# A gated convolution layer with the depthwise 3x3 taps moved into small TensorE tiles

### What does this kernel compute?

```
def _L1_conv_ref(x, w_in, w_dw, fft_mask, w_out):      # x is group-normalized
    y = einsum('oc,bchw->bohw', w_in, x)               # 48 -> 288 channels
    # 8x8 patches: rfft2, times a mask per channel, irfft2
    y = patches(y); y = irfft2(rfft2(y) * fft_mask); y = unpatch(y)
    y = conv_general_dilated(y, w_dw, (1, 1), padding=1, feature_group_count=288)   # depthwise 3x3
    x1, x2 = split(y, 2, axis=1)                       # 144 channels each
    g = gelu(x1, approximate=False) * x2
    return einsum('oc,bchw->bohw', w_out, g)           # 144 -> 48

x = x + L0(gn(x)); x = x + L1(gn(x)); x = x + L2(gn(x)); x = x + L3(gn(x))
```

### What does the change do?

The 288 channels are grouped anew: 64 channels (E, 32 of each half of the gate), 112 rows (D, 48 and 48 with 16 rows of padding) and 128 channels (A, 64 of each half). All 9 taps of A and E are done on TensorE, all 9 of D on VectorE. A is worked in 64x64 tiles of the array: two row halves (the two halves of the gate, each to a PSUM bank of its own) by two column halves (two quarters of the strip), in two batches. E is worked in 32x32 tiles, two of rows by four of columns, in one batch. VectorE's links for D cover 4 rows (1024 elements) instead of 2. The projection has three products a quarter instead of two. A step has 16 slots and works on three strips: front, taps, and projection with residual. `xt` is doubled, and loads and stores all go through SyncE's queue. The core of the diff:

```diff
     S1 = S + 1
+    U = S // 2
     NC = 304
-    LO, M = (0, 96, 192), (96, 96, 112)
-    PE_TAPS = (4, 4, 3)
-    SLOTS = 20
-    CHAIN = NQ * sum(9 - t - 1 for t in PE_TAPS)
+    LO, M, MZ = (0, 64, 176), (64, 112, 128), (WIDE, 112, 128)
+    E, D, A = 0, 1, 2
     HI = slice(64, 112)
+    HALF = 2 * QPX
+    LINKS = 18
+
+    CONV = {3: (0, 0, 3), 4: (0, 3, 5), 5: (0, 5, 7), 6: (0, 7, 9), 8: (1, 0, 3), 9: (1, 3, 5), 10: (1, 5, 7), 11: (1, 7, 9),
+            13: (2, 0, 3), 14: (2, 3, 6), 15: (2, 6, 9)}
+    CHAIN = (0, 0, 0, 1, 1, 1, 1, 1, 2, 3, 1, 0, 1, 1, 3, 2)
...
+        xt = [sb(f"xt{i}", [WIDE, NT, 128]) for i in range(2)]
         x, xr, out = sb("x", [CP, SROWS, WP]), sb("xr", [CP, SROWS, WP]), sb("out", [CP, SROWS, WP])
         win, w = sb("win", [CP, NC]), sb("w", [WIDE, NC])
         fold = sb("fold", [CP, 128])
-        dwc = sb("dwc", [112, 3, 9])
-        diag = sb("diag", [112, sum(PE_TAPS), 112])
+        dwc = sb("dwc", [128, 3, 9])
+        diag_e, diag_a = sb("diag_e", [64, 9, 32]), sb("diag_a", [128, 9, 64])
         mask40, mask = sb("mask40", [40, NC]), sb("mask", [128, NC])
-        wo1, wo2 = sb("wo1", [96, WIDE]), sb("wo2", [112, WIDE])
+        wo = sb("wo", [128, 7, WIDE])
         ys = [sb(f"ys{i}", [128, NC]) for i in range(2)]
         ym = [sb(f"ym{i}", [128, NC]) for i in range(2)]
-        z = [[sb(f"z{i}{g}", [112, SROWS + 2, WP]) for g in range(3)] for i in range(2)]
-        zero = sb("zero", [112, 2, WP])
-        acc = [[sb(f"acc{i}{g}", [112, QPX]) for g in range(3)] for i in range(2)]
-        ga, gc = sb("ga", [96, QPX]), sb("gc", [112, QPX])
-        g1 = [sb(f"g1{i}", [96, QPX]) for i in range(2)]
-        g2 = [sb(f"g2{i}", [112, QPX]) for i in range(2)]
+        z = [[sb(f"z{i}{g}", [M[g], SROWS + 2, WP]) for g in range(3)] for i in range(2)]
+        acc = sb("acc", [112, 2, HALF])
+        ga = sb("ga", [128, QPX])
+        g_a = [sb(f"g_a{i}", [128, QPX]) for i in range(2)]
+        g_e = sb("g_e", [128, QPX])
+        g_d = sb("g_d", [112, 2, HALF])
         p_in, p_f, p_y = pb("p_in"), pb("p_f"), pb("p_y")
         p_z = [pb(f"p_z{g}") for g in range(3)]
         p_conv = [pb(f"p_conv{i}") for i in range(2)]
...
         def pipeline(eng, begin, step):
-
             n0 = b * S1 + 2
             begin(n0)
-            step(n0, 0, True, True, False)
-            with eng.Fori(0, S // 2) as u:
-                step(n0 + u * 2 + 1, 1, False, True, True)
-                step(n0 + u * 2 + 2, 0, False, True, True)
-            step(n0 + S1, 1, False, False, True)
+            step(n0, 0, True, False, False, True)
+            step(n0 + 1, 1, True, True, False, True)
+            with eng.Fori(0, U - 1) as u:
+                step(n0 + u * 2 + 2, 0, True, True, True, True)
+                step(n0 + u * 2 + 3, 1, True, True, True, True)
+            step(n0 + S, 0, True, True, True, False)
+            step(n0 + S + 1, 1, False, True, True, False)
+            step(n0 + S + 2, 0, False, False, True, False)
...
+                def spectrum(n, k):
+                    pe.wait_ge(in_copied, n * NT + (k + 1))
+                    pe.wait_ge(masked, n * NT + k)
+                    pe.matmul(p_f[:, 0:NC], env.c("dft"), ys[k % 2][:], start=True, stop=True).then_inc(f_ready, 1)
+
+                def inverse(n, k):
+                    pe.wait_ge(masked, n * NT + (k + 1))
+                    if k % 4 == 0:
+                        pe.wait_ge(z_copied, n * 12 + 3 * (k // 4))
+                    for g in range(3):
+                        mm = pe.matmul(p_z[g][0:MZ[g], k % 4 * 128:k % 4 * 128 + 128], ym[k % 2][:, LO[g]:LO[g] + MZ[g]],
+                                       env.c("idft"), start=True, stop=True)
+                    mm.then_inc(inv_ready, 1)
+
+                def taps(m, zs, batch, lo, hi):
+
+
+                    g, size, diag = (A, 64, diag_a) if batch < 2 else (E, 32, diag_e)
+                    if lo == 0:
+                        pe.wait_ge(mul_ready, m * 5 + (-2, 1, 2)[batch])
+                        pe.sem_inc(turn, 1)
+                    for k in range(lo, hi):
+                        dy, dx = divmod(k, 3)
+                        for r in range(2):
+                            for c in range(128 // size):
+                                q = c + (2 * batch if batch < 2 else 0)
+                                mm = pe.matmul(p_conv[r][size * c:size * (c + 1), :], diag[size * r:size * (r + 1), k, :],
+                                               zs[g][size * r:size * (r + 1), QROWS * q + dy:QROWS * (q + 1) + dy, dx:dx + W],
+                                               start=(k == 0), stop=(k == 8))
+                    if hi == 9:
+                        mm.then_inc(conv_ready, 1)
+
+                def step(n, par, front, mid, back, more):
+                    m, o = n - 1, n - 2
+                    for t in range(NT):
+                        if front:
 
                             if t == 0:
                                 pe.wait_ge(xt_ready, n + 1)
                             pe.wait_ge(in_copied, n * NT + t)
+                            pe.matmul(p_in[:, 0:NC], xt[par][:, t, :], w[:], start=True, stop=True).then_inc(in_ready, 1)
+                        if front and t >= 1:
+                            spectrum(n, t - 1)
+                        if mid and t == 0:
+                            spectrum(m, NT - 1)
+                        if front and t >= 2:
+                            inverse(n, t - 2)
+                        if mid and t < 2:
+                            inverse(m, NT - 2 + t)
+                        if back and 3 <= t < 3 + NQ:
+
+                            q = t - 3
+                            pe.wait_ge(mul_ready, m * 5)
+                            pe.wait_ge(res_ready, o * NQ + q)
+                            pe.matmul(p_y[0:WIDE, :], wo[:, q % 2, :], g_a[q // 2][:], start=True, stop=False)
+                            pe.matmul(p_y[0:WIDE, :], wo[:, 2 + q, :], g_e[:], start=False, stop=False)
+                            pe.matmul(p_y[0:WIDE, :], wo[0:112, 6, :], g_d[:, q // 2, q % 2 * QPX:(q % 2 + 1) * QPX], start=False, stop=True).then_inc(y_ready, 1)
+                        if mid and t == 3:
+                            pe.wait_ge(z_copied, n * 12)
+                            pe.wait_ge(zrow_ready, n * 3)
+                        if mid and t in CONV:
+                            taps(m, z[1 - par], *CONV[t])
                 pipeline(pe, begin, step)
...
+                def copy_z(n, zs, j):
+                    act.wait_ge(inv_ready, n * NT + (4 * j + 4))
+                    if j == 0:
+                        act.wait_ge(conv_ready, (n - 1) * 3)
+                        act.wait_ge(chain, (n - 1) * LINKS)
+                    for g in range(3):
+                        act.activation(zs[g][:, 2:2 + SROWS, 1 + 64 * j:65 + 64 * j].rearrange("p y (t x) -> p t y x", x=16),
+                                       p_z[g][0:M[g], :].rearrange("p (t y x) -> p t y x", y=SROWS, x=16), ACT.Copy).then_inc(z_copied, 1)
+                def begin(n0):
+                    tokens(n0, 0)
+                def step(n, par, front, mid, back, more):
+                    m, o = n - 1, n - 2
+                    for t in range(NT):
+                        if front:
+                            act.wait_ge(in_ready, n * NT + (t + 1))
+                            act.wait_ge(f_ready, n * NT + (t - 1))
+                            act.activation(ys[t % 2][:], p_in[:, 0:NC], ACT.Copy).then_inc(in_copied, 1)
+                        if mid and t == 2:
+                            copy_z(m, z[1 - par], 3)
+                        if front and t in (6, 10, 14):
+                            copy_z(n, z[par], t // 4 - 1)
+                        if front and t == 3:
                             act.wait_ge(z_copied, n * 12)
+                            act.wait_ge(conv_ready, m * 3)
+                            act.wait_ge(chain, m * LINKS)
+                            if mid:
+                                for g in range(3):
+                                    act.activation(z[par][g][:, 0:2, :], z[1 - par][g][:, SROWS:SROWS + 2, :], ACT.Copy).then_inc(zrow_ready, 1)
+                            else:
+                                act.sem_inc(zrow_ready, 3)
+                        if more and t == 11:
+                            tokens(n + 1, 1 - par)
+                        if mid and t in (7, 12):
+                            h = t // 12
+                            act.wait_ge(conv_ready, m * 3 + (h + 1))
+                            act.wait_ge(mul_ready, m * 5 + (1 if h else -2))
+                            act.activation(ga[:], p_conv[0][:], ACT.Gelu).then_inc(gelu_ready, 1)
+                        if back and t == 0:
+                            act.wait_ge(conv_ready, m * 3)
+                            act.wait_ge(mul_ready, m * 5 - 3)
```

(202 more changed lines are left out.)

19 lines of the change are left out of this document (9 added, 10 removed).

### What did one profiled run look like?

The page is one execution under the profiler, slowest core; times in us unless marked ns, Lnnn a source line. Parts: engine busy times, 40 slices in busy tenths (PEclk is TensorE's granted clock), DMA queues, the critical chain, the costliest instruction groups (busy, mean ns, idle before and its releaser), DMA issues. The chain is left out here.

```text
span 33634.8 us, 387027 instructions
## 1 busy us (share of the span) xinstructions
PE 26936.1 (80%) x121076; PEld 17799.9 (53%) x121076; DVE 19521.7 (58%) x30088; ACT 7269.4 (22%) x13627; POOL 10044.0 (30%) x8836
## 2 busy tenths in 40 slices
PE   2998998766779989666779988767789987767799
PEld 2774446454544446455544454545544464545577
DVE  4337885454558875444468864545578855555433
ACT  1332221121222221122222211212222211111122
POOL 0000000366650000566620001666600003877300
PEclk9999997877789998777789988877899978888899
DMA  2110002433320004333310014333300025545433
GB/s 86 39 35 16 16 15 80 99 91 87 92 67 16 15 15 112 90 92 92 89 43 16 15 42 109 94 88 93 90 17 16 15 75 117 121 112 121 93 74 73
DMA packets 760288, 2245.71 MB, mean 67 GB/s; under 512 B 218964, under 2 KB 428948, under 8 KB 622744
## 3 DMA queue, kind: packets, MB, share of 16 engines
q1 hardware_dynamic: 318112, 1200.30, 15.6%
q0 software_dynamic: 441408, 1037.60, 12.3%
HBM read 1859.89 MB, written 385.13 MB: 67 GB/s over the span
## 5 line engine op out<-in xcount | busy, mean ns | idle before, releaser
L1495 POOL DMA_INDIRECT e_got<-table,e_idx x8192 | 9660.4, 1179 | 4388.8 <-issue 2572.1
L823 PE MATMUL b_p_conv<-b_z,b_diag 96*96 96x512 f32 (+1 forms) x11616 | 5260.7, 593 | 37.9 <-DVE b_acc L942 21.3
L942 DVE SCALAR_TENSOR_TENSOR b_acc<-b_z,b_dwc,b_acc 96x512 f32<-96x512 f32 (+1 forms) x6864 | 5144.6, 750 | 243.3
L491 PE MATMUL a_p_qk<-a_wst,a_stack 125*128 125x192 f32 x12288 | 2788.0, 355 | 1139.5 <-issue 1080.1
L823 PEld LDWEIGHTS b_p_conv<-b_z,b_diag 96*96 96x96 f32 (+1 forms) x11616 | 1853.7, 166 | 2452.6 <-issue 2366.8
L785 POOL DMA_DIRECT2D planes<-b_out x132 | 67.8, 514 | 9921.3 <-DVE b_out L966 9921.3
L491 PEld LDWEIGHTS a_p_qk<-a_wst,a_stack 125*128 125x128 f32 x12288 | 2194.9, 203 | 1366.4 <-issue 1256.7
L283 PE MATMUL d_p<-d_xs,d_ws 125*96 125x512 f32 x9216 | 2612.0, 428 | 263.7 <-issue 227.1
L881 ACT ACTIVATE b_ys<-b_p_in 128x304 f32<-128x304 f32 x2112 | 890.7, 422 | 6929.5 <-PE b_p_in L832 6929.5
L845 PE MATMUL b_p_z<-const,b_ym 128*96 128x128 f32 (+1 forms) x12672 | 1771.0, 275 | 725.3 <-ACT b_z L887 601.5
L845 PEld LDWEIGHTS b_p_z<-const,b_ym 128*96 128x96 f32 (+1 forms) x12672 | 1595.7, 167 | 1199.3 <-ACT b_z L887 767.3
(11 more groups left out here) (267 smaller groups left out, 39155.7 us busy)
## 6 DMA issues: line engine op xcount, KB each, us to landing
e_got<-table,e_idx POOLq DMA_INDIRECT x8192
a_stack<-in_xp SPq DMA_DIRECT2D x256, 387.0 KB
c_stack<-planes SPq DMA_DIRECT2D x256, 387.0 KB
d_stack<-planes SPq DMA_DIRECT2D x256, 387.0 KB
table<-i_acc SPq DMA_DIRECT2D x256, 384.0 KB, 2.3
b_x<-planes SPq DMA_DIRECT2D x132, 395.1 KB
b_xr<-planes POOLq DMA_DIRECT2D x132, 395.1 KB, 4.7
planes<-b_out POOLq DMA_DIRECT2D x132, 395.1 KB, 4.0
```

Source lines behind the costliest of these rows:

```text
L491: pe.matmul(dst_, st[:, row, dx + 128 * t:dx + 128 * t + 128], wst[:, dx, 0:2 * C2], start=(dx == 0), stop=False)
L823: mm = pe.matmul(p_conv[i % 2][0:M[g], :], diag[0:M[g], base + k, 0:M[g]], z[1 - par][g][0:M[g], QROWS * q + dy:QROWS * (q + 1) + dy, dx:d ...
L942: ins = dve.scalar_tensor_tensor(out=a, in0=z[1 - par][g][0:M[g], QROWS * q + dy:QROWS * (q + 1) + dy, dx:dx + W], scalar=dwc[0:M[g], g, k ...
L1495: pool.indirect_dma_start(out=self.got[k % 4][:, t, j * REC:(j + 1) * REC], out_offset=None, in_=self.flat, in_offset=bass.IndirectOffsetO ...
```

### What were the times without the change?

| what | value |
|---|---|
| measured time, median of 3 (lowest to highest) | 33597.17 us (33520.05 to 33633.24) |
| time of the profiled execution | 33636.36 us |
| its span in the profile | 33634.8 us |
| TensorE matmul busy over the span | 26936.1 us, 80% |
| VectorE busy | 19521.7 us, 58% |
| ScalarE busy | 7269.4 us, 22% |
| GpSimd busy | 10044.0 us, 30% |
| mean granted TensorE clock | 0.887 |

### What was predicted before the run?

TensorE's throughput was taken to bound layer 1's strip, VectorE close behind. A net 11.2 us a strip, less about 4 and 1 to 2, left about 5.7 us, 0.75 ms: 32,850 us, range 32,100 to 34,300.

### What happened to the run time?

The edit cost 1.0% of the run time.

The changed kernel takes 33894.7 us against 33548.04 us (medians of 10 runs each): a ratio of 1.0103, 95% interval 1.0083 to 1.0122. It is 1.0% slower, where 2.2% faster was forecast; the time lies inside the stated range, on the wrong side of the kernel before.

What follows compares the result with a forecast made beforehand.

Steps and rivals of the forecast that it cites:

- TensorE bounds layer 1, and VectorE leaves the path: Layer 1's steady stretch: TensorE busy 92%, VectorE 81%; TensorE's throughput bounds the strip, VectorE gets relief, so the gain is TensorE's.
- the 27 reckoned: VectorE's links in layer 1: 18 of twice the length would take about 27 us, for 48 before.
- misread as 75.7 us: Length of a layer 1 strip before the change, taken from the 132 stores' idle and busy time: 75.7 us.
- The taps go from 37.8 to 23.2 us a strip if the tiles stream side by side, and about 4 us of that is lost on the small ones: TensorE's taps: 88 instructions become 288, 15.5 + 7.7 us if four and eight tiles stream at once; 32x32 batch about 4 us short.
- The third projection product costs 3.4 us: Projection on TensorE: a third product adds 8 x 0.43 = 3.4 us a strip.
- 1 to 2 us more for latency and for the pipeline's ends: Layer 1 strip: 1 to 2 us lost to latency between batches sharing one pair of banks and the longer pipeline's ends.
- The clock stays as it is: TensorE in layer 1: read at full clock in the steady stretch, with no term for a fall.
- The strongest way to slower: TensorE's taps: only row halves overlap, taps cost 62 us, 27.5 us a strip more, about 37.2 ms; slower overall had chance 0.32.

### Why was the prediction wrong?

The kernel became slower because TensorE's clock, which had stood at 2.4 GHz through nearly all of layer 1, fell to 1.2 GHz 234 times and stayed there for 1877 us in all (8 times and 173 us before). The falls came at TensorE's waits, most of them beside the batch of taps in 32x32 tiles. With matmuls of no use put into seven of the waits of each strip, and nothing else changed, the time at 1.2 GHz was 559 us, and the kernel took 33322 us against 33718 us for the kernel before on the same chip, a ratio of 0.9887 instead of 1.0103.

Point by point:

- *TensorE bounds layer 1, and VectorE leaves the path.* Right. VectorE's busy share in layer 1 went from 81% to 45%; its 18 links took about 21.8 us a strip (16 of 1.27 us and 2 of 0.74), less than the 27 reckoned. The strip's length was misread as 75.7 us; it was 79.7 us from store to store.
- *The taps go from 37.8 to 23.2 us a strip if the tiles stream side by side, and about 4 us of that is lost on the small ones.* The mechanism was right, and cost less than feared: three taps take 2.74 us in either shape at full clock, so a strip's taps cost 25.0 us there, 1.8 us above the ideal instead of 4, of which the two 64x64 batches are 16.8 us (8.4 each) and the 32x32 batch 8.2 us. Column tiles run side by side as row tiles do. The Trainium skill, page "TensorEngine Tiling (Array Packing)", section "Key Properties", says that different tiles can execute weight loads and matmuls in parallel; the trace agrees, with 3.8 instructions in flight in 64x64 tiles and 7.5 in 32x32.
- *The third projection product costs 3.4 us.* Right: its 1056 instructions take 0.43 us each, eight a strip.
- *1 to 2 us more for latency and for the pipeline's ends.* Too small; it came to 5.4 us. TensorE's idle time in layer 1 went from 989 to 1559 us, 4.3 us a strip. The largest parts: the waits for the copies of z (ahead of `p_z`) grew from 725 to 808 us, the waits of taps for the pair of PSUM banks that the batches share from 38 to 334, of the projection from 41 to 156, and 129 us came at the loop's end with no engine to wait for. Beside that the first matmul of a token takes about 0.1 us longer after taps in tiles (0.61 against 0.52 us to the next start), eleven times a strip, 1.1 us.
- *The clock stays as it is.* The prediction read the steady stretch of layer 1 at full clock and took all terms of its sum at it, with nothing set aside for a fall; this is the step that failed. Matmul time spent at 1.2 GHz rose from 70 to 1699 us in layer 1 (each matmul from its start to the next one's start, or its own end). Half of the difference, 815 us or 6.2 us a strip, is work that full clock would have saved.

The sum with these sizes, a strip, over the whole of layer 1: -12.8 for the taps, +3.4 for the projection, +4.3 and +1.1 for waits and slower starts, +6.2 for the clock, 2.2 us more in all, against 345 / 132 = 2.6 us more measured. Without the last term the strip would have been 4.0 us shorter, about 0.5 ms over 132 strips (an estimate from these terms), and the kernel faster.

What brings the clock down is told by the falls and the time at 1.2 GHz around the second and the third of a strip's three batches of taps (the changed kernel has the first two in 64x64 tiles, the third in 32x32), each counted from the wait ahead of the batch to the wait ahead of the next one:

| kernel | second batch: falls, us at 1.2 GHz | third batch: falls, us at 1.2 GHz | ratio |
|---|---|---|---|
| changed kernel | 48, 164 | 181, 1531 | 1.0103 |
| third batch in 64x64 tiles too | 102, 348 | 86, 296 | 0.9929 |
| second batch in 32x32 tiles too | 129, 1704 | 204, 1570 | 1.0298 |
| changed kernel, waits filled with matmuls | 0, 0 | 63, 394 | 0.9887 |

In the changed kernel the rest of the 1877 us lies at the first batch (17 us) and at the beginning and end of the layer in each image (165 us). Most of the lost time takes both a wait and a batch in small tiles beside it. A batch in 32x32 tiles, which covers 64 of the array's 128 rows here, has far more time at 1.2 GHz around it than one in 64x64 tiles with the same waits, 1531 against 296 us for the third batch and 1704 against 164 for the second, though TensorE shows as busy while it runs. But with the waits filled the same 32x32 batch had 2 falls in the first two of its three parts; the other 61 came behind its last part, 56 of them at the wait at the loop's end, which was not filled. And the kernel before had the waits for the copies of z as often and nearly as long, between taps that use 96 or 112 rows one after another, without a fall. The Trainium skill, page "TensorE: Matmul & The Clock Gate", section "HAM oscillation — how this bites in real kernels", tells of waits for DMA between bursts of matmuls, about 3 to 5 us long, that bring the clock down each time. The trace agrees in kind, with shorter waits: here 1.5 to 2.2 us were enough beside batches in tiles. Why the same wait does no harm between the old taps stays open: the size of the tiles, the rows left unused and the number of instructions were not told apart, and for 57 of the 234 falls no such taps ran in the 4 us ahead of the wait.

The strongest way to slower that was named, tiles that overlap only two by two (37.2 ms), did not happen.

### What carries over to other kernels?

When matmuls are moved into small tiles, price them at both levels of the clock: three taps in 32x32 tiles that take 2.74 us at 2.4 GHz took 5.30 us once the clock had fallen, and they helped to bring it down. A wait that did no harm before can do harm beside them: here the waits of 1.5 us for the copies of z. Read the granted clock of the stretch before and after; if it fell, look at what TensorE did ahead of the falls, and fill its waits with matmuls that delay nothing else, or shorten the waits. A faster engine also meets its waits sooner: after a cut in TensorE's work, recount what hid each wait.

### What did the runs show of the hardware that was not expected?

- Tiles of one array start almost together. At the head of the second batch the records show the four 64x64 tiles starting 6 to 7 ns apart (3301.854, 3301.860, 3301.867, 3301.874 us), and the second pass on each about 0.45 to 0.48 us later (3302.305, 3302.341, 3302.348, 3302.354). The source has one matmul for a tile, and the records show the first passes of all four tiles ahead of the second ones; why was not looked into.
- TensorE can show 100% busy at half clock: the 8 us from 3328.00 have 8.00 us of matmul at a granted clock of 0.50.
- 1291 us of matmuls whose results nobody reads made layer 1 0.6 ms shorter (11069 to 10457 us).
- With the larger loop body TensorE stands for about 2.2 us at a loop's end (3.5 us once) with no engine to wait for, 129 us in all (none in the kernel before); in the run with half as many instructions in the third batch it was 49 us. That code loading is behind it was not tested.
